# Side stages of a mixture-of-experts kernel dealt out anew over the blocks of a sample, with deeper rings for the inputs

## The diff under test

The side stages are dealt out anew. Turn, both heads and logits of sample p+2 run in blocks 0 to 3 of sample p, the projection halves of p-1 in blocks 4 and 7, and down and up, now of sample p+3, in blocks 5 and 6. Normalising follows in block 7. During the first sample the blocks hold down to logits of sample 2, and then down and up of sample 3. VectorE's choosing steps are put in another order (the denominator and its reciprocal are steps 2 and 4, before 8 and 9) and dealt out by two tables, `BEFORE` and `BEHIND`: steps ahead of the drain of a block's side stage, and steps between this drain and the weighting. The input x has seven buffers for six, with a semaphore each; xT and the profile have three for two, and are loaded one sample earlier. GpSimd's and ScalarE's side work follows the stages. What is computed stays the same.

```diff
-XRING, TRING, LRING = 6, 2, 3
+XRING, TRING, LRING = 7, 3, 3
 
 DOWN, DB, LG, LB, UP, UB = 0, 256, 257, 259, 261, 517
 PW = UB + D
 
-EARLY = {0: "down", 1: "up", 2: "project0", 3: "project1", 4: "turn", 5: "heads0", 6: "heads1", 7: "logits"}
-AHEAD = {"down": 2, "up": 2, "turn": 2, "heads0": 2, "heads1": 2, "logits": 2, "project0": -1, "project1": -1}
 DRAINS = {"down": 1, "up": 1, "turn": 2, "heads0": 1, "heads1": 1, "route": 1, "logits": 1, "project0": 1, "project1": 1, "experts": 1}
-LATE = {5: ("route", 1)}
 SUMS = 2 * GROUPS
+FIRST_PAIR = (("down", 2), ("up", 2), ("turn", 2), ("heads0", 2), ("heads1", 2), ("logits", 2), ("down", 3), ("up", 3))
+BEFORE = {0: (1, 3), 1: (4, 5), 2: (6, 8), 3: (9, 11), 4: (11, 13), 5: (14, 19)}
+BEHIND = {0: (3, 4), 1: (5, 6), 2: (8, 9), 4: (13, 14)}
...
+def stage(p, g):
+
+    if p == 0:
+        return FIRST_PAIR[g]
+    name, s = (("turn", p + 2), ("heads0", p + 2), ("heads1", p + 2), ("logits", p + 2),
+               ("project0", p - 1), ("down", p + 3), ("up", p + 3), ("project1", p - 1))[g]
+    return (name, s) if real(s) and p < SAMPLES else (None, None)
...
-            if real(p + AHEAD[EARLY[g]]) and not (g in (2, 3) and p == SAMPLES):
-                use(1, (EARLY[g], p + AHEAD[EARLY[g]]))
+            if stage(p, g)[0]:
+                use(1, stage(p, g))
             if k == 0:
                 use(1, ("route", 0))
             if 0 <= k - 1 < LAST:
                 use(0, ("experts", k - 1, 0))
                 use(1, ("experts", k - 1, 1))
-            if g in LATE and real(p + LATE[g][1]) and p < SAMPLES:
-                use(0, (LATE[g][0], p + LATE[g][1]))
+            if g == 5 and real(p + 1):
+                use(0, ("route", p + 1))
...
+            load_wb(0, 1)
+            load_sample(3)
+            load_parts(1, 0)
+            store_route(1)
+            load_wb(1, 0)
+            load_sample(4)
+            store_parts(2)
+            for p in range(1, SAMPLES):
+                if p >= 2:
+                    store_out(p - 2)
+                load_parts(p, 1)
                 load_wb(p, 1)
-                if p > 0:
-                    store_out(p - 1)
-                if real(p + 3):
-                    load_xT(p + 3)
-                    load_x(p + 3)
-                    load_profile(p + 3)
+                if real(p + 4):
+                    load_sample(p + 4)
+                if real(p + 2):
+                    store_parts(p + 2)
                 if real(p + 1):
                     load_parts(p + 1, 0)
                     store_route(p + 1)
                     load_wb(p + 1, 0)
-                if real(p + 2):
-                    store_parts(p + 2)
+            store_out(SAMPLES - 2)
...
             for p in range(SAMPLES + 1):
                 for g in range(BLOCKS):
                     k = BLOCKS * p + g
-                    if g == 0 and real(p + 2):
-                        add_up_bias(p + 2)
-                    if g == 2 and real(p + 2):
-                        inverse_deviation(p + 2)
-                    if g == 5 and real(p):
+                    name, s = stage(p, g)
+                    if name == "down":
+                        add_up_bias(s)
+                    if name == "up":
+                        inverse_deviation(s)
+                    if name == "logits":
+                        low_parts(s)
+                    if g == 2 and 1 <= p < SAMPLES:
+                        bias_residual(p - 1)
+                    if g == 7 and p == SAMPLES - 1:
                         bias_residual(p)
-                    if g == 7 and real(p + 2):
...
+                    name, s = stage(p, g)
                     for j in range(GE):
                         gelu(GE * k + j)
-                        if j == 0 and g == 1 and real(p + 1):
-                            half_angle(p + 1)
-                        if j == 1 and g == 0 and real(p + 2):
-                            rectify(p + 2)
-                        if j == 1 and g == 7 and real(p + 2):
-                            high_parts(p + 2)
+                        if j == 0 and g > 0 and stage(p, g - 1)[0] == "logits":
+                            half_angle(stage(p, g - 1)[1])
+                        if j == 1 and k == 0:
+                            half_angle(1)
+                        if j == 1 and name == "down":
+                            rectify(s)
+                        if j == 1 and name == "logits":
+                            high_parts(s)
 
...
                 if n == 2:
+                    dve.wait_ge(tanh_ready, s + 1)
+                    last = v.tensor_scalar(e_den[:], th[s % 2][:], -1.0, 1.0, ALU.mult, ALU.add)
+                if n == 3:
                     after(1)
                     last = v.tensor_tensor(by_head(t_one), by_head(t_s), wide(t_m), ALU.is_equal)
-                if n == 3:
+                if n == 4:
                     after(2)
...
-            choose(1, 0, 2)
+            choose(1, 0, 1)
             for p in range(SAMPLES + 1):
                 for g in range(BLOCKS):
                     k = BLOCKS * p + g
-                    conditioned, chosen, mixed = real(p + 2), real(p + 1), real(p - 1) and p < SAMPLES
-                    if g == 0 and chosen:
-                        choose(p + 1, 2, 7)
-                    if g == 1:
-                        if k == 1:
-                            keep_route(0)
-                        if chosen:
-                            choose(p + 1, 7, 8)
-                        if conditioned:
-                            residual(p + 2)
-                            statistics(p + 2)
-                    if g == 2:
-                        if chosen:
-                            choose(p + 1, 9, 10)
-                        if mixed:
-                            finish(p - 1, 0)
-                        if chosen:
-                            choose(p + 1, 10, 11)
-                    if g == 3:
-                        if conditioned:
-                            normalise(p + 2)
-                        if mixed:
-                            finish(p - 1, 1)
-                        if chosen:
-                            choose(p + 1, 11, 12)
-                    if g == 4:
-                        if chosen:
-                            choose(p + 1, 12, 13)
-                        if conditioned:
-                            scale_ynT(p + 2)
-                        if chosen:
-                            choose(p + 1, 13, 14)
-                    if g == 5:
-                        if chosen:
-                            choose(p + 1, 14, 15)
-                        if conditioned:
-                            keep_heads(p + 2, 0)
-                        if chosen:
-                            choose(p + 1, 15, CHOOSE)
-                    if g == 6:
-                        if chosen:
-                            keep_route(p + 1)
-                        if conditioned:
-                            keep_heads(p + 2, 1)
-                    if g == 7:
-                        if conditioned:
-                            logit_differences(p + 2)
-                            choose(p + 2, 0, 2)
+                    name, s = stage(p, g)
+                    if k == 1:
+                        keep_route(0)
+                    if g == 6 and real(p + 1):
+                        keep_route(p + 1)
+                    if g == 6 and real(p + 2):
+                        choose(p + 2, 0, 1)
+                    if k == 2:
+                        normalise(2)
+                    if k == BLOCKS:
+                        normalise(3)
+                    if p >= 1 and g == 7 and real(p + 3):
+                        normalise(p + 3)
+                    if g in BEFORE and real(p + 1):
+                        choose(p + 1, *BEFORE[g])
+                    if name == "up":
+                        residual(s)
+                        statistics(s)
+                        aggregate(s)
+                    if name == "turn":
+                        scale_ynT(s)
+                    if name in ("heads0", "heads1"):
+                        keep_heads(s, int(name[-1]))
+                    if name == "logits":
+                        logit_differences(s)
+                    if name in ("project0", "project1"):
+                        finish(s, int(name[-1]))
+                    if g in BEHIND and real(p + 1):
+                        choose(p + 1, *BEHIND[g])
                     if 0 <= k - 1 < LAST:
                         for h in range(2):
                             weight(k - 1, h)
                             if k == LAST:
                                 sum_last(h)
-                    if g == 1:
-                        if conditioned:
-                            aggregate(p + 2)
-                        if chosen:
-                            choose(p + 1, 8, 9)
...
-                            if g == 0 and real(p + 2):
-                                down(p + 2)
```

(107 more changed lines are left out.)

## The computation

```python
z = relu(hidden @ Wd + bd)
y = hidden + z @ Wu + bu
h = (y - mu) * rsqrt(var + 1e-5) * g + b
t = (h @ Wm + bm).reshape(bs * L * 8, 32)
w = softmax(t @ expert_emb)
topw, topi = top_k(w, 2)
hmid = gelu(einsum('td,edi->tei', t, W1) + b1)       # 16 experts, 128 hidden
eo = einsum('tei,eio->teo', hmid, W2) + b2
comb = sum of eo[topi] * topw
out = x + (comb.reshape(bs, L, 256) @ Wo + bo)
```

## The kernel as it stood

| what | value |
|---|---|
| time, median of 3 runs | 680.66 us (680.04 to 681.58) |
| the profiled execution: time, span | 680.46 us, 678.7 us |
| granted TensorE clock, mean | 0.986 of full speed |
| busy: TensorE, VectorE, ScalarE, GpSimd | 93%, 76%, 82%, 59% of the span |
| chain that ended last | TensorE 66%, VectorE 23%, issue 5% |
| ScalarE GELU (L432) | 512 instructions, 1116 ns each |
| VectorE weighting (L606) | 512 instructions, 478 ns each |
| VectorE normalising (L478) | 32 instructions, 1045 ns each |
| DMA of the data queue | 73.5% of 16 engines' span |

### Profiler output for the unedited kernel

The page is one execution under the profiler, slowest core; times in us unless marked ns, Lnnn a source line. Parts: engine busy times, 40 slices in busy tenths (PEclk is TensorE's granted clock), DMA queues, the critical chain, the costliest instruction groups (busy, mean ns, idle before and its releaser), DMA issues.

```text
span 678.7 us, 14893 instructions
## 1 busy us (share of the span) xinstructions
PE 631.8 (93%) x5728; PEld 403.1 (59%) x5728; DVE 514.9 (76%) x1072; ACT 554.4 (82%) x569; POOL 401.8 (59%) x387
## 2 busy tenths in 40 slices
PE   4779999999999999999999999999999999999996
PEld 3545666666566666656666566666656666655553
DVE  1868796878869687887869788786978878677344
ACT  1377988879898887988888889888888988898983
POOL 2226656567675655766566576666656665565563
PEclk9799999999999999999999999999999999999998
DMA  8569797869679686877968687696959869483920
GB/s 202 150 177 224 183 210 165 192 153 218 148 185 215 137 197 157 210 163 164 222 145 200 148 207 177 157 214 144 211 133 213 189 140 213 99 210 96 216 65 16
DMA packets 39928, 116.46 MB, mean 172 GB/s; under 512 B 5810, under 2 KB 26674, under 8 KB 35762
## 3 DMA queue, kind: packets, MB, share of 16 engines
q1 hardware_dynamic: 39858, 115.52, 73.5%
HBM read 100.82 MB, written 14.68 MB: 170 GB/s over the span
## 4 chain that ended last, share of the span: by engine, by line
PE 66%; DVE 23%; issue 5%; ACT 2%; DMA 2%; SPq 1%; DVEq 0%
PE psum L811 28%; PE psum L820 24%; DVE wout L606 7%; PE psum L786 4%; PE psum L755 4%; DVE t_rest L528 3%; PE psum L733 2%; ACT hid L432 2%; PE psum L769 2%; DVE t_q L534 2%; DVE t_one L525 2%; DMA hid<-in_w 1%; DVE hT L492 1%; DVE t_q L570 1%; PE psum L778 1%
## 5 line engine op out<-in xcount | busy, mean ns | idle before, releaser
L432 ACT ACTIVATE hid<-psum,b_s 128x1024 f32<-128x1024 f32 x512 | 533.2, 1116 | 90.5 <-PE psum L811 90.5
L353 POOL TENSOR_TENSOR total<-total,wout 128x512 f32<-128x512 f32 x190 | 244.4, 1286 | 178.8 <-DVE wout L606 164.4
L811 PE MATMUL psum<-parts,w_s 128*128 128x512 f32 x1024 | 315.8, 430 | 4.0 <-ACT hid L432 3.8
L606 DVE SCALAR_TENSOR_TENSOR wout<-psum,b_s,wb 128x256 f32<-128x256 f32 x512 | 218.7, 478 | 59.0 <-PE psum L820 54.7
L820 PE MATMUL psum<-hid,w_s 128*32 128x256 f32 x4096 | 248.5, 383 | 1.7 <-DVE wout L606 1.7
L811 PEld LDWEIGHTS psum<-parts,w_s 128*128 128x128 f32 x1024 | 181.2, 190 | 85.6 <-issue 40.7
L820 PEld LDWEIGHTS psum<-hid,w_s 128*32 128x32 f32 x4096 | 120.4, 110 | 114.4 <-ACT hid L432 36.8
L348 POOL TENSOR_TENSOR total<-wout 128x512 f32<-128x512 f32 x32 | 42.6, 1330 | 51.3 <-DVE wout L606 51.3
L492 DVE TENSOR_SCALAR hT<-psum,bm_s 128x256 f32<-128x256 f32 x30 | 14.5, 483 | 35.0 <-PE psum L755 35.0
L335 POOL TENSOR_TENSOR lo<-hT,hi 128x256 fp32r<-128x256 f32 x32 | 27.3, 869 | 15.6 <-ACT hi L404 14.8
L755 PE MATMUL psum<-ynT,wm_s 128*128 128x256 f32 x128 | 34.7, 398 | 1.6 <-DVE ldiff L501 1.6
(11 more groups left out here) (56 smaller groups left out, 368.8 us busy)
## 6 DMA issues: line engine op xcount, KB each, us to landing
wb<-route_scratch SPq DMA_DIRECT2D x124, 512.0 KB, 9.0
parts<-parts_scratch SPq DMA_DIRECT2D x64, 256.0 KB, 7.1
xT<-in_xt SPq DMA_DIRECT2D x16, 256.0 KB, 5.3
pf<-in_prof SPq DMA_DIRECT2D x16, 256.0 KB, 5.9
xin<-in_x SPq DMA_DIRECT2D x16, 256.0 KB, 6.2
parts_scratch<-hi SPq DMA_DIRECT2D x32, 128.0 KB
parts_scratch<-lo SPq DMA_DIRECT2D x32, 128.0 KB
out_rows<-fin SPq DMA_DIRECT2D x15, 256.0 KB, 5.2
```

Source lines behind the costliest of these rows:

```text
L353: nc.gpsimd.tensor_tensor(total[:], total[:], wout[:, g, h * HALF:(h + 1) * HALF], ALU.add).then_inc(summed, 1)
L432: nc.scalar.activation(hid[k % 2][:, j], hidden_banks(n), ACT.Gelu, bias=b1_s[:, e:e + 1]).then_inc(gelu_done, 1)
L606: last = nc.vector.scalar_tensor_tensor(out=wout[:, g, at:at + TOK], in0=single[h][:, j * TOK:(j + 1) * TOK], scalar=b2_s[:, e:e + 1], in1 ...
L811: last = nc.tensor.matmul(hidden_banks(n)[:, cols], w1_s[:, e], parts[c][:, cols], start=True, stop=True)
```

## On the chip

Run time went down by 1.4%.

The changed kernel takes 670.96 us (median of 4 runs, 669.82 to 672.06) against 680.58 us for the kernel before on the same chip: the ratio is 0.9857, with a 95% interval of 0.9836 to 0.9877. It is 9.6 us faster, within the range of the prediction.

A forecast was written before the change was run, and what follows sets the result against it. TensorE was taken to set the time, losing roughly 1.3 us a sample waiting for VectorE. The terms 12.6 + 4.5 - 3 - 2 = 12 us off 680.7 gave 668.5 us, range 663 to 676, chance of faster 0.88.

The forecast's parts named there:

- undisturbed sample: TensorE: eight blocks of 4.77 us make 38.2 us, with the route transposes 38.7; roughly 1.3 us a sample is lost.
- The route wait: TensorE before the route transposes: wait for VectorE's weighting falls from 1.04 to 0.2 us, 15 times 0.84, or 12.6 us.
- The up wait: TensorE before the up matmul: 12 waits for VectorE, 4.8 us in all, go nearly whole; gain 4.5 us.
- New waits in the steady samples: VectorE 0.5 us over its room in block 1, tight in blocks 6 to 7: cost 0.2 us a sample, 3 us.
- The start: First pairs: normalising stands right ahead of the turn, twice, costing about 2 us.
- its terms: Whole kernel: gains of 12.6 and 4.5 us, costs of 3 us in the samples and 2 us in the first pairs.
- forecast's own term: First pairs: VectorE normalises right ahead of TensorE's turn, twice, for about 2 us.
- The way to slower: Blocks 6 and 7: VectorE drains the single bank late, TensorE waits 1.2 us a sample; 684 us, slower at chance 0.06.

## Review

### Why the change makes the kernel faster, by about what was forecast, through two errors that cancel

**Main cause.** TensorE sets the time, and in each sample it waited for VectorE at two places. The change deals VectorE's small steps out so that it reaches its weighting in time there. The block that ends with the route transposes went from 6.10 to 5.25 us and the block with the up matmul from 5.44 to 4.79, so a sample takes 38.45 us for 39.93. (The forecast's undisturbed sample of 38.7 us was a little long: it took all eight blocks at 4.77 us, and the one with the turn takes 4.47.) The dealing of the steps does most of it: with every side stage left where it was and only the steps spread evenly, the sample took 38.65 us and the kernel 663.3 us for 680.6. The deeper rings and earlier loads alone changed nothing (680.9 us, ratio 1.0008 with an interval of 0.999 to 1.0026). With two more steps put into block 5 of the changed kernel, VectorE came 1.78 us later to its weighting and a sample took 1.78 us more.

**The route wait: right.** The forecast was that the transposes wait 0.2 us for VectorE's weighting in place of 1.04. They wait 0.23 us in a steady sample, and the block is 0.85 us shorter. The chain of the changed kernel through this place:

```profile
341.73 1.04 PE psum L825 x16
342.77 0.03 issue
342.80 0.89 DVE wout L633 x2
343.69 0.14 issue
343.82 0.41 PE psum L782 x2
```

The first expert bank is full at 342.77 us, VectorE is free and drains it in 0.89 us, and the transposes use that bank. What is left of the wait is this drain beside the second bank's filling. By these rows no dealing of steps would take it away; that was not tried by itself.

**The up wait: right in kind, too small.** TensorE waited for VectorE before the up matmul, 4.8 us over 12 samples, 0.4 us each, and the forecast took 4.5 us as the gain. Measured are 0.65 us a sample. The matmuls behind a wait are slower too: before, the four of up took 1.13 us on the chain behind their wait, and 0.86 us where they follow without one. Wait and refill together are 0.66 us.

**New waits in the steady samples: wrong.** As a price of the new order the forecast set 0.2 us a sample, 3 us in all, for block 1 with the reciprocal, a heads drain and the step of 1.39 us, and for blocks 6 and 7. None came. Groups of VectorE in one steady sample (305.4 to 343.8 us) of the changed kernel show why for block 1:

```profile
L558 DVE RECIPROCAL e_den<-e_den 128x256 f32<-128x256 f32 x1 | 1.7, 1743 | 0.0
...
L561 DVE SCALAR_TENSOR_TENSOR t_rest<-t_one,ldiff 128x256 f32<-128x256 f32 x1 | 0.4, 415 | 0.0
```

The step that took 1385 ns before takes 415 ns where it now stands. A duration from a row was carried to a place where it doesn't hold. What goes with it is GpSimd's adding, as told below: before, the step ran beside it, and here it began behind it. Others went the other way: the first choosing step took 424 ns in block 7 and takes 1401 in block 6. VectorE is busy for 539 us for 515, which costs nothing, since it is in time where TensorE waits for it.

**The start: right in kind, far too small.** The forecast was 2 us in all for normalising right ahead of the turn, twice. For the twelve steady intervals its terms make 12 x 0.94 = 11.3 us, and 16.5 were measured. For all ahead of them its terms make a gain of 3 x 0.94 - 2 = 0.8 us, and a loss of 5.5 us was measured. The two errors nearly cancel, so the predicted 668.5 us stand close to the 671.0 measured: that closeness is luck. The loss lies in four stretches:

- From the first to the second route transposes, 4.0 us. The turn of sample 2 moved from block 4 to block 2. There it needs the single bank that the first weighting drains, and this weighting waits for the first routing weights to land. They land no later than before, 8.81 us behind the first route transposes for 9.07. What grew is the work behind the landing: to the end of the expert matmuls it is 8.07 us for 3.98. Of the rise, normalising is 1.60 us, the turn and two hidden matmuls, which now stand behind the landing, 1.12, the weighting of a second bank 0.77, and the experts took 3.54 us for 2.86. TensorE stood still for 4.23 us against 1.72, and both kernels have a stretch near 1.2 GHz behind it. With normalising moved ahead of the weighting TensorE still waited 3.45 us. Two more side stages (second heads and logits) also lie in this interval, and cost little: near the end of both kernels a block without a side stage takes 4.47 us, as long as ScalarE's four GELUs of 1.117 us, and a block with one 4.79. So a side stage is 0.3 us of a block, not the 0.86 us that TensorE spends on it. A second profile of the changed kernel lost 4.7 us here, with a wait of 5.04 us.
- From the second to the third, where the steady gain is missing (40.32 us, before 39.96). This is the forecast's own term at its size: VectorE normalises sample 3 right ahead of its turn, TensorE waited 1.73 us, and the block took 6.31 us for 4.47.

```profile
80.46 1.64 DVE wout L633 x4
82.10 2.32 DVE yn L504 x2
84.42 0.05 issue
84.46 0.66 PE psum L750 x4
```

- From the third to the fourth, which gained nothing either. The routing weights of the first half of the heads came late, as these two rows of the DMA queue and one of VectorE (timeline of the changed kernel) show:

```profile
112.71 0.33 SPq L250 DMA_DIRECT2D route_scratch<-routeT  x1
118.95 3.23 SPq L261 DMA_DIRECT2D wb<-route_scratch  x4
...
131.75 1.66 DVE L633 SCALAR_TENSOR_TENSOR wout<-psum,b_s,wb 128x256 f32<-128x256 f32 x4 [2.53 <-issue]
```

  The load of the weights may start once the route is stored: 6.24 us after the store's issue here, 1.74 us in the next sample. VectorE then idled 2.53 us, and TensorE waited 1.19 us for it. All three profiles of this layout have it (40.1 to 40.7 us in the two others for this interval, 39.92 here). Here the store was issued 2.57 us behind the load of the `parts`, in the next sample 7.90 us behind it; whether that made it slow is not settled, as no run separates the two.
- Ahead of the first route transposes, 1.2 us, of which 0.87 is the landing of the first profile. It isn't a cost of the change: a second profile of the same kernel reached this mark at 38.0 us, the kernel before at 37.8.

Of the 16.5 us of the steady intervals, 0.67 us are no gain in waiting: in the last of the twelve neither kernel has the long waits any more, and two side stages fewer lie in it after the change.

**The way to slower: did not happen.** The forecast's way to a slower kernel had VectorE drain the single bank late in blocks 6 and 7, 1.2 us a sample. These blocks take 4.78 us each in the steady samples, the length of an undisturbed one.

### What to carry to other kernels

Where one engine sets the time and waits for another at a few fixed places, count for each of its periods what the helper has to do ahead of the piece that is waited for, and move small steps out of the crowded periods before moving whole stages. Here steps alone gave 1.28 of 1.48 us a sample and cost nothing at the start (27.51 us from the first to the second route transposes, before 28.34). A new order must be followed through the first periods by itself, where a load that nobody waits for later may still be on its way.

### What the runs showed of the hardware

The same VectorE step on 128x256 floats takes 0.41 us or up to 1.5 us, by what GpSimd does meanwhile. With two more steps put into block 5 of the changed kernel, e_q squared ran from 276.54 us for 1.39 us, and GpSimd's adding from 274.93 to 277.65 us. In the changed kernel the same step began at 337.45 us, behind an adding that ended at 336.91, and took 0.41 us. The weighting, whose tensor inputs are one in PSUM and one in SBUF, takes 477 to 479 ns in all kernels, beside GpSimd or not. The Trainium skill, page GPSIMD Engine Reference, section Specifications, says that GpSimd shares its SBUF interfaces with VectorE, with contention for VectorE instructions that have two SBUF inputs or run in a two-port mode; these traces agree. The cost is not the same each time: two such steps side by side took 0.88 and 1.39 us, and in the changed kernel one that began 0.15 us before an adding ended (330.51 us, adding from 329.37 to 330.66) took 0.43 us, though the next adding began at 330.80.

A wait of TensorE can cost more than its length. In the changed kernel, behind 4.23 us of standing still, the granted clock was 0.57 over the next stretch of 4 us, so mostly 1.2 GHz, and the expert matmuls took 3.54 us, where 1.86 is usual. With two more steps put into block 5 the waits of 2 us before the route transposes brought such a stretch in some samples and none in others, about 1.6 us each. The length of the wait alone does not decide it: behind 1.72 us the kernel before fell to 0.65, while behind 1.73 us the changed kernel and behind 1.74 us the kernel with only its steps dealt evenly stayed at 1.00. The Trainium skill, page TensorE: Matmul & The Clock Gate, section Part 1: The HAM clock gate (the "warmup" mystery), lists two states of the clock, 1.2 and 2.4 GHz, and says that a gate picks between them by how busy the engine has been recently; the stretches of these runs agree, with 0.50 to 0.53 inside the slow ones and 1.00 in the steady samples.
